# Token stage of a metaformer layer: x added by accumulating DMAs, a ring of four token-major pairs, pooling one step later

## The chip, the cores and the metric

The kernel runs on the 8 cores of one Trainium2 chip, each of which works on 32 of the 256 images. Its time is that of the slowest core, in microseconds of the device. A core has the matrix engine (PE, with weight loads PEld), the vector engine (DVE), the scalar engine (ACT), GpSimd (POOL), 16 DMA engines, and SyncE (SP), which here only issues DMAs. Engines run their own queues in order and meet at semaphores.

## The reference

```python
def _ln_c(v, eps=1e-6):        # over the 128 channels of a pixel
...
y = jnp.einsum('bchw,ckh->bckw', _ln_c(x), P)       # per channel, 32 x 32
y = lam[0] * y;  y = jnp.where(y >= 0, y, 0.2 * y)
x = x + batchnorm(y)           # mean and variance over images and pixels
t = x.transpose to (batch, 1024 tokens, 128)
n = _ln_t(t)                   # over the 128 features of a token
logits = n @ gate_w.T + gate_b                      # 64 experts
probs = softmax(logits, axis=tokens)
vals, idx = top_k(probs, 8) over the tokens of each expert
pooled[e] = sum_k vals[k, e] * n[idx[k, e]]
h = gelu(pooled[e] @ weight1[e]);  o = h @ weight2[e]     # with bias rows
out = t + scatter of vals[k, e] * o[e] to token idx[k, e]
```

## The kernel before

The first stages (up to about 757 us) normalise all 256 images over channels, convolve them and collect the statistics of the batch norm. Each core keeps y of its own 32 images in SBUF. The last stages (from about 1027 us) load the experts' weights, compute the expert outputs, load back the masks of all pairs from m_dram and store the result.

Between them lies the token stage, which the change is about. It takes the 32 images as 16 pairs (NP = 16) in a software pipeline: run_phase2 calls step2(p, ...) for p from -2 to 17 on every engine, and flags say which parts of which pair a step holds: `first` works on pair p+2, `early` on p+1, `mid` on p, `late` and `last_` on p-1 and p-2. Each engine has its own step2 and runs its parts in the order in which they are written. Per pair:

- turn_y (DVE, L940, two per pair): y of an image is brought back to pixel order, written to slot(n). scaled_y (ACT, L760): the batch norm's scale and bias. add (POOL, L1114): x1 = slot(n) + x. The x comes through a ring of three buffers xb (load_xb, SP, L405).
- turn_x1 (PE, L551): eight 128 x 128 transposes into the PSUM banks pst. copy_x1 (ACT, L767): copied into x1t, a ring of three pairs. stats (DVE, L949): variance of each token; then a small tensor_scalar (L955). rstd (POOL, L1106): power of -0.5 into r2.
- logits (PE, L559) into the banks psm; the multiplication by r2 (DVE, L970) writes ls; eight turns of ls (PE, L569) into pslt; the maximum of 8 (DVE, L976) and two small operations (L978, L980); two exponentials (ACT, L776, L777).
- match_replace (DVE, L964) and a subtraction (POOL, L1120) give m, the eight largest probabilities per expert, which SP stores (store_m, L409). Eight turns of m (PE, L587) into pst; the multiplication by r2 (DVE, L993) writes mt; the pooling (PE, L598) is mt times x1t; three small operations (ACT, L793 to L798), one turn (PE, L579) and a copy into pooled (ACT, L786).

On DVE a step holds, in order: match(p-1), ls(p), max(p), statistics and variance of image 0 of p+1, turn_y of image 0 of p+2, statistics and variance of image 1, turn_y of image 1, mt(p-1), reciprocal(p). On PE: turns of ls(p), turn_x1 of p+1 image 0, small turn, turn_x1 image 1, turns of m(p-1), logits(p+1), pooling(p-1). pst serves both images of turn_x1 in turn, and the turns of m.

SP's queue holds load_xb, store_m, the bias rows and the weight loads in one order. A weight load waits for the pooling whose x1t, or the step whose buffer, it overwrites (load_w1, load_w2).

Of the kernel before, what the change touches and what calls it, by code (L numbers as in the profile page):

```python
# [9 lines left out]
ALU = mybir.AluOpType  # L10
# [40 lines left out]
XB = 3  # L51
# [43 lines left out]
def metaformer_program(nc, own_x, own_tiles, rest_tiles, conv_p, lam, gamma, beta, gate_w, gate_b,  # L95
# [4 lines left out]
    with ExitStack() as ctx:  # L100
# [96 lines left out]
        xb = [carve(HW), carve(HW)]  # L197
        xb_at = cut["w"]
        xb.append(carve(HW))
# [87 lines left out]
        xb_here = [sem(f"xb_here{i}") for i in range(XB)]  # L287
# [3 lines left out]
        x1_sum = sem("x1_sum")  # L291
# [61 lines left out]

        def run_phase2(step, start):
            for p in range(start, NP + 2):
                step(p, first=p + 2 < NP, early=0 <= p + 1 < NP, mid=0 <= p < NP, late=1 <= p <= NP, last_=p >= 2)

        @block.sync
        def _(sp):
# [40 lines left out]
            def load_xb(n):  # L400
                if n >= XB:
                    wait_for(sp, x1_sum, n - XB + 1)
                else:
                    wait_normed(sp, GPC * (CHUNKS - 1) + 1)
                sp.dma_start(xb[n % XB], own_x[n, :, :]).then_inc(xb_here[n % XB], 16)  # L405

# [4 lines left out]
            def load_w1(g):  # L411
                if g == 0:
                    wait_for(sp, pool_ready, NP - 2)
                elif g == 1:
                    wait_for(sp, x1_sum, B)
# [16 lines left out]

            for n in range(XB):
                load_xb(n)
            for q in range(NP):
                for n in (2 * q + XB, 2 * q + XB + 1):
                    if n < B:
                        load_xb(n)
                if q == NP - 1:
                    wait_for(sp, x1_sum, B)  # L440
                    sp.dma_start(b1_rows[0:E, :], weight1[:, P, :]).then_inc(bias_here, 16)
                    sp.dma_start(b2_rows[0:E, :], weight2[:, HID, :]).then_inc(bias_here, 16)
                if q >= 1:
                    store_m(q - 1)
# [44 lines left out]
        def _(pe):  # L489
# [52 lines left out]
            psm = banks(4, 2).rearrange("p (k m) -> p k m", k=8)  # L542
            pslt = banks(6, 2)

            def step2(p, first, early, mid, late, last_):
                def turn_x1(q, b):

                    wait_for(pe, x1_sum, 2 * q + b + 1)
                    wait_for(pe, tx_copied, 2 * q + b)
                    for k in range(8):  # L550
                        last = pe.transpose(pst[:, k, :], slot(2 * q + b)[:, k * P:k * P + P], ident[:, :])  # L551
                    last.then_inc(tx_ready, 1)

                def logits(q, b):

                    wait_for(pe, ls_done, q)
# [6 lines left out]

                if mid:
# [6 lines left out]
                if early:  # L571

                    wait_for(pe, mt_taken, p - 1)
                    turn_x1(p + 1, 0)
                if last_:

                    wait_for(pe, pl_done, p - 1)
                    wait_for(pe, pt_taken, p - 2)
                    pe.transpose(pspt, pl, ident[:, :]).then_inc(pt_ready, 1)  # L579
                if early:  # L580
                    turn_x1(p + 1, 1)
                if late:

                    wait_for(pe, m_ready, p)
                    wait_for(pe, tx_copied, 2 * p + 4 if early else 2 * NP)
# [3 lines left out]
                if early:  # L589
                    logits(p + 1, 0)  # L590
                    logits(p + 1, 1)
                if late:

                    wait_for(pe, mt_taken, p)
                    wait_for(pe, pl_done, p - 1)
                    for k in range(8):
                        for b in range(2):
                            last = pe.matmul(psy[b * E:b * E + E, 0:P], mt[:, k, b * E:b * E + E],  # L598
                                             x1t[(p - 1) % 3, b][:, k, :], start=(k == 0), stop=(k == 7))
                    last.then_inc(pool_ready, 1)  # L600
# [71 lines left out]
        def _(act):  # L672
# [79 lines left out]
            pst = banks(2, 2)  # L752
            pslt = banks(6, 2)

            def step2(p, first, early, mid, late, last_):
# [6 lines left out]
                def copy_x1(q, b):  # L762
                    wait_for(act, tx_ready, 2 * q + b + 1)

                    wait_for(act, pool_ready, q - 2)
                    wait_for(act, tx_stats, 2 * (q - 2))
                    act.activation(x1t[q % 3, b].rearrange("p k c -> p (k c)"), pst, ACT.Copy).then_inc(tx_copied, 1)  # L767

                if early:
                    copy_x1(p + 1, 0)  # L770
                if mid:
# [6 lines left out]
                if early:  # L778
                    copy_x1(p + 1, 1)
                if first:  # L780
                    scaled_y(p + 2, 0)
                if first:
                    scaled_y(p + 2, 1)
                if last_:
                    wait_for(act, pt_ready, p - 1)
                    act.activation(pooled[:, :, 2 * (p - 2):2 * (p - 2) + 2].rearrange("p e b -> p b e"),  # L786
                                   banks(1, 1)[:, 0:P].rearrange("p (b e) -> p b e", b=2), ACT.Copy).then_inc(pt_taken, 1)
                if late:

                    wait_for(act, pool_ready, p)  # L790
                    wait_for(act, inv_ready, p)
                    wait_for(act, pt_ready, p - 1)
# [382 lines left out]
```

## Time and profile before

| | |
|---|---|
| median of 3 runs | 1215.42 us (1214.68 to 1215.8) |
| profiled execution | 1206.63 us; span of its slowest core 1205.1 us |
| spans of the 8 cores | 1195.0 to 1205.1 us |
| busy over the span | DVE 76%, POOL 64%, ACT 64%, PE 54% |
| chain that ended last | PE 26%, issue 26%, POOL 15%, DVE 11%, ACT 10%, DMA 8% |
| mean granted PE clock, slowest core | 0.663 |

The shares are means over stages with different limits, so they don't tell what bounds the token stage; the rows below are read from that stage. PEclk is the clock that PE was granted, as a part of 2.4 GHz. "idle before" an instruction is the time in which its engine stood still ahead of it, with the instruction that released it. Rows give the start in us from the start of the span, then the duration.

### The profile page before, as it was taken

Reading aid. Unit: us, or ns where it says so; the run is one execution under the profiler, and the core shown is the slowest. Engines: PE = TensorE matmul, PEld = TensorE weight load, DVE = VectorE, ACT = ScalarE, POOL = GpSimd, SP = SyncE. Lnnn points to the kernel's source line nnn. Section 1 sums busy time; section 2 is a strip of 40 time slices with the busy share of each in tenths; the row PEclk is TensorE's granted clock in tenths of the full one; section 3 lists DMA queues with packets and bytes.
Section 4 is the critical chain, followed back from the end, with each engine's and each line's share of the span. In section 5 each row is a group of like instructions: output and inputs, shape, how many; then the busy total and the mean of one; then the engine's idle time right before and its main releaser. Section 6 shows DMA issues by size and latency. Waiting matters only on the chain.

```text
span 1205.1 us, 49088 instructions; the slowest of 8 cores (1195.0 to 1205.1 us)
## 1 busy us (share of the span) xinstructions
PE 654.6 (54%) x19593; PEld 495.1 (41%) x19593; DVE 915.4 (76%) x2116; ACT 765.2 (64%) x1560; POOL 774.6 (64%) x1713
## 2 busy tenths in 40 slices
PE   0055555564554554555454657365666666777373
PEld 0044434443443443344333445355655556343221
DVE  4889999999998997988987985577888774111075
ACT  2588989989988997897897996344444442100010
POOL 3798898998898887888887990456667664000000
PEclk9998555555555555555555555568888888877698
DMA  8966465547537636536436510123333325999999
GB/s 236 327 199 196 146 236 212 182 174 266 182 144 258 210 133 226 187 108 261 171 126 218 194 69 5 53 71 106 106 106 106 106 89 163 297 319 319 313 326 343
DMA packets 70128, 225.53 MB, mean 187 GB/s; under 512 B 4300, under 2 KB 8268, under 8 KB 69772
## 3 DMA queue, kind: packets, MB, share of 16 engines
q1 hardware_dynamic: 62764, 204.55, 50.1%
q10 hardware_dynamic: 7136, 17.83, 4.2%
q8 instruction: 156, 2.56, 0.9%
q14 instruction: 72, 0.59, 0.2%
HBM read 196.15 MB, written 26.08 MB: 184 GB/s over the span
## 4 chain that ended last, share of the span: by engine, by line
PE 26%; issue 26%; POOL 15%; DVE 11%; ACT 10%; DMA 8%; ACTq 1%; SPq 1%; DVEq 0%; POOLq 0%
PE ps L509 15%; POOL arena_g L1066 11%; DMA arena_w<-weight 5%; ACT arena_g L727 5%; DVE arena_w L949 3%; PE ps L598 3%; DMA arena_g<-rest_tiles 2%; DVE arena_s L872 2%; PE ps L569 2%; PE ps L666 1%; ACT arena_w L767 1%; PE ps L551 1%; ACT arena_w L693 1%; DVE arena_s L901 1%; DVE arena_w L993 1%
## 5 line engine op out<-in xcount | busy, mean ns | idle before, releaser
L509 PE MATMUL ps<-arena_g,arena_w 32*32 32x128 f32 x16384 | 378.2, 411 | 324.5 <-issue 269.9
L509 PEld LDWEIGHTS ps<-arena_g,arena_w 32*32 32x32 f32 x16384 | 291.1, 135 | 411.3 <-issue 383.7
L1066 POOL TENSOR_SCALAR arena_g<-arena_w,arena_s 128x128 f32<-128x128 f32 x538 | 237.2, 460 | 7.5 <-POOL arena_s L1058 7.3
L1066 POOL TENSOR_SCALAR arena_g<-arena_g,arena_s 128x128 f32<-128x128 f32 x538 | 238.2, 463 | 4.1 <-POOL arena_s L1058 4.1
L901 DVE BATCH_NORM_STATS2 arena_s<-arena_w 128x6 f32<-128x512 f32 x392 | 239.9, 671 | 0.2 <-issue 0.2
L693 ACT ACTIVATE arena_w<-ps 128x2048 f32<-128x2048 f32 x112 | 185.3, 1654 | 68.0 <-PE ps L509 61.4
L872 DVE BATCH_NORM_STATS2 arena_s<-arena_w 128x6 f32<-128x256 f32 x512 | 169.8, 408 | 10.2 <-DMA arena_w<-rest_tiles 10.2
L872 DVE BATCH_NORM_STATS2 arena_s<-arena_g 128x6 f32<-128x256 f32 x512 | 169.6, 408 | 8.3 <-DMA arena_g<-rest_tiles 8.3
L727 ACT ACTIVATE arena_g<-arena_w,arena_s 128x128 f32<-128x128 f32 x418 | 167.6, 484 | 7.3 <-POOL arena_s L1058 7.3
L727 ACT ACTIVATE arena_g<-arena_g,arena_s 128x128 f32<-128x128 f32 x418 | 167.8, 486 | 5.9 <-POOL arena_s L1058 5.9
L1114 POOL TENSOR_TENSOR arena_g<-arena_g,arena_w 128x1024 f32<-128x1024 f32 x31 | 73.4, 2366 | 26.6 <-ACT arena_g L760 24.6
L1106 POOL TENSOR_TENSOR arena_w<-arena_w,neg_half 128x8 f32<-128x8 f32 x32 | 52.9, 1652 | 53.6 <-DVE arena_w L955 53.6
L760 ACT ACTIVATE arena_g<-arena_g,bn 128x1024 f32<-128x1024 f32 x31 | 38.4, 1240 | 56.6 <-DVE arena_g L940 56.6
L940 DVE STREAM_TRANSPOSE arena_g<-arena_g 128x1024 f32<-128x1024 f32 x31 | 64.2, 2071 | 0.1
L821 ACT ACTIVATE arena_s<-ps 128x512 f32<-128x512 f32 x16 | 9.6, 598 | 84.5 <-PE ps L622 84.5
L598 PE MATMUL ps<-arena_w 128*64 128x128 f32 x512 | 42.7, 336 | 36.1 <-DVE arena_w L993 36.1
L1028 DVE COPY arena_w<-ps 128x128 f32<-128x128 f32 x16 | 4.7, 292 | 75.1 <-PE ps L642 72.9
L880 DVE RECIPROCAL arena_s<-arena_s 128x32 f32<-128x32 f32 x64 | 22.3, 349 | 50.7 <-ACT arena_s L676 50.4
L949 DVE BATCH_NORM_STATS2 arena_w<-arena_w 128x6 f32<-128x256 f32 x128 | 45.3, 420 | 12.5 <-ACT arena_w L767 12.5
L598 PEld LDWEIGHTS ps<-arena_w 128*64 128x64 f32 x512 | 38.7, 176 | 38.0 <-issue 38.0
L767 ACT ACTIVATE arena_w<-ps 128x1024 f32<-128x1024 f32 x32 | 32.7, 1023 | 31.7 <-PE ps L551 31.2
L1048 POOL TENSOR_SCALAR arena_s<-arena_s 128x32 f32<-128x32 f32 x64 | 14.6, 228 | 57.0 <-DVE arena_s L880 53.4
(130 smaller groups left out, 1042.5 us busy)
## 6 DMA issues: line engine op xcount, KB each, us to landing
arena_g<-rest_tiles SPq DMA_DIRECT2D x28, 2048.0 KB, 15.1
arena_w<-rest_tiles SPq DMA_DIRECT2D x27, 2048.0 KB, 9.6
arena_w<-weight SPq DMA_DIRECT2D x32, 1024.0 KB, 12.7
arena_w<-own_x SPq DMA_DIRECT2D x32, 512.0 KB, 5.0
out<-arena_g ACTq DMA_DIRECT2D x31, 512.0 KB, 10.8
arena_w<-own_tiles SPq DMA_DIRECT2D x4, 2048.0 KB, 8.8
arena_g<-own_tiles SPq DMA_DIRECT2D x4, 2048.0 KB, 12.5
m_scratch<-arena_w SPq DMA_DIRECT2D x16, 512.0 KB, 3.0
```

The lines of the kernel that those rows point to most:

```text
L509: last = pe.matmul(half[S * j:S * j + S, w * 512 + b * COLS:w * 512 + (b + 1) * COLS], pw[rows, j * QUADS + q, :], z[g % 2][rows, :, :, (4 ...
L598: last = pe.matmul(psy[b * E:b * E + E, 0:P], mt[:, k, b * E:b * E + E], x1t[(p - 1) % 3, b][:, k, :], start=(k == 0), stop=(k == 7))
L693: act.activation(evicted(m)[:, :, 0:cut_at], half[:, :, 0:cut_at], ACT.Prelu, alpha=NEG_SLOPE).then_inc(v_done, 1)
L727: last = act.activation(home(n)[:, k, :, :], raw(n)[:, k, :, :], ACT.Identity, bias=ln_nmr[i][:, s:s + 1], scale=ln_r[i][:, s:s + 1])
L767: act.activation(x1t[q % 3, b].rearrange("p k c -> p (k c)"), pst, ACT.Copy).then_inc(tx_copied, 1)
L872: last = dve.bn_stats(st[:, s:s + 2, :].rearrange("p k t -> p (k t)"), raw(GI * u + b)[:, k:k + 2, :, :].rearrange("p k q j -> p q j k"))
L901: dve.bn_stats(y_st[g % 2][:, t, b, :, :].rearrange("p h t -> p (h t)"), src).then_inc(y_dve, 1)
L940: dve.transpose(slot(n).rearrange("p (s a k) -> p a k s", a=WQ, k=KW), y_of(n).rearrange("p (q a k) -> p a k q", k=KW, a=WQ)).then_inc(ty_ ...
L949: last = dve.bn_stats(st[:, k:k + 2, :].rearrange("p k t -> p (k t)"), place[:, k:k + 2, :].rearrange("p k c -> p c k"))
L1066: last = pool.tensor_scalar(home(n)[:, k, :, :], raw(n)[:, k, :, :], ln_r[i][:, s:s + 1], ln_nmr[i][:, s:s + 1], ALU.mult, ALU.add)
L1106: pool.tensor_tensor(r2[q % 3].rearrange("p (k b) -> p b k", b=2)[:, b, :], var2[:, b, :], neg_half[:, 0:8], ALU.pow).then_inc(r_ready, 1)
L1114: pool.tensor_tensor(slot(n), slot(n), xb[n % XB], ALU.add).then_inc(x1_sum, 1)
```

## The change

- x is no longer loaded into xb and added by POOL. POOL issues a DMA per image that adds x from memory to slot(n) in SBUF (accumulate). Its completion is counted in one of four semaphores x1_sum[n % 4]. load_xb and xb go away; SP's queue keeps the stores of m, the bias rows and the weights.
- x1t holds four pairs in place of three. The two images of a pair are turned into two PSUM places, pst and psm, so that the second turn doesn't wait for the first copy.
- The pooling, with its small operations, is done a step later (a flag `later`), and the loop has one more step.
- Order on PE: turn_x1 of p+1 image 0, turns of ls(p), turn_x1 image 1, pooling(p-2), small turn, turns of m(p-1), logits(p+1).
- Order on DVE: match(p-1), ls(p), both turn_y of p+2, max(p), both statistics of p+1, mt(p-1), reciprocal(p). The variance's tensor_scalar moves to POOL, ahead of the power.
- Order on POOL: subtraction, both accumulating DMAs, then variance and power of both images. Order on ACT: copy, scaled_y, copy, scaled_y, exponentials, pooled, small operations.
- The loads of w1 wait for poolings NP - 3 and NP - 2, as their places in SBUF have moved.

```diff
-        for i in (1, 2, 0):
+        for i in (0, 2, 3):
             for b in range(2):
                 x1t[i, b] = carve(HW).rearrange("p (k c) -> p k c", k=8)
...
-            for p in range(start, NP + 2):
-                step(p, first=p + 2 < NP, early=0 <= p + 1 < NP, mid=0 <= p < NP, late=1 <= p <= NP, last_=p >= 2)
+            for p in range(start, NP + 3):
+                step(p, first=p + 2 < NP, early=0 <= p + 1 < NP, mid=0 <= p < NP, late=1 <= p <= NP,
+                     later=2 <= p <= NP + 1, last_=3 <= p)
...
+            psx = [pst, psm]
...
-                    wait_for(pe, x1_sum, 2 * q + b + 1)
-                    wait_for(pe, tx_copied, 2 * q + b)
+                    n = 2 * q + b
+                    wait_for(pe, x1_sum[n % 4], 16 * (n // 4 + 1))
                     for k in range(8):
-                        last = pe.transpose(pst[:, k, :], slot(2 * q + b)[:, k * P:k * P + P], ident[:, :])
+                        last = pe.transpose(psx[b][:, k, :], slot(2 * q + b)[:, k * P:k * P + P], ident[:, :])
...
+                if early:
+                    wait_for(pe, mt_taken, p - 1)
+                    turn_x1(p + 1, 0)
                 if mid:
                     wait_for(pe, ls_done, p + 1)
...
                 if early:
+                    wait_for(pe, ls_done, p + 1)
+                    turn_x1(p + 1, 1)
+                if later:
                     wait_for(pe, mt_taken, p - 1)
+                    wait_for(pe, pl_done, p - 2)
+                    (pooling of pair p - 2)
...
                 if early:
+                    wait_for(pe, tx_copied, 2 * p + 4)
                     logits(p + 1, 0)
                     logits(p + 1, 1)
...
 DVE
-                    wait_for(dve, tx_stats, 2 * q + b + 1)
-                    wait_for(dve, r_ready, 2 * q + b - 1)
-                    dve.tensor_scalar(var2[:, b, :], st[:, :, 2], 1.0 / P, EPS_T,
-                                      ALU.mult, ALU.add).then_inc(v_ready, 1)
...
+                if first:
+                    turn_y(p + 2, 0)
+                    turn_y(p + 2, 1)
                 if mid:
                     wait_for(dve, lt_ready, p + 1)
...
 POOL
+                    wait_for(pool, tx_stats, 2 * q + b + 1)
+                    pool.tensor_scalar(var2[:, b, :], st2[b][:, :, 2], 1.0 / P, EPS_T,
+                                       ALU.mult, ALU.add).then_inc(v_ready, 1)
                     wait_for(pool, v_ready, 2 * q + b + 1)
...
                     wait_for(pool, t_ready, n + 1)
-                    wait_for(pool, xb_here[n % XB], 16 * (n // XB + 1))
-                    pool.tensor_tensor(slot(n), slot(n), xb[n % XB], ALU.add).then_inc(x1_sum, 1)
+                    pool.dma_start(slot(n), own_x[n, :, :], accum_op=ALU.add).then_inc(x1_sum[n % 4], 16)
```

## Rows read from the trace of the kernel before

**Rows 1.** Busy time by stage, slowest core; then PEclk, DMA share, GB/s.
```profile
781.00:797.00 16.00, 8.45 (x88) 7.63 (x88) 11.05 (x22) 7.10 (x8) 8.00 (x5) 0.61 0.18 58
...
843.00:859.00 16.00, 11.58 (x143) 10.58 (x143) 12.70 (x23) 7.24 (x13) 10.94 (x7) 0.81 0.29 100
...
873.70:888.00 14.30, 8.04 (x124) 7.14 (x121) 11.97 (x23) 7.23 (x12) 10.01 (x6) 0.95 0.32 111
...
1040.00:1205.00 165.00, 99.53 (x1000) 50.93 (x990) 51.58 (x61) 14.69 (x30) 0.00 (x0) 0.80 0.99 324
```

**Rows 2.** The instructions of line L970: min/median/max ns, first and last start.
```profile
L970 DVE TENSOR_TENSOR arena_w<-ps,arena_w x16: 1203/1223/1239, 780.9 to 1007.2; 128x1024 f32<-128x1024 f32 x16
```

**Rows 3.** Waits of DVE, 812 to 994 us: total us, times, longest.
```profile
DVE arena_w L975 <- PE ps L569: 15.7, 7, 3.6
DVE arena_w L976 <- PE ps L569: 10.7, 5, 2.7
```

**Rows 4.** Timeline of DVE, one step.
```profile
873.65 1.24 DVE L970 TENSOR_TENSOR arena_w<-ps,arena_w 128x1024 f32<-128x1024 f32 x1
...
876.42 1.23 DVE L976 MAX8 arena_w<-ps 128x8 f32<-128x1024 f32 x1
...
878.02 0.16 DVE L980 TENSOR_TENSOR arena_w<-gate_b_col,arena_w 128x1 f32<-128x1 f32 x1
878.42 1.43 DVE L949 BATCH_NORM_STATS2 arena_w<-arena_w 128x6 f32<-128x256 f32 x4 [0.24 <-ACT arena_w L767]
880.02 0.17 DVE L955 TENSOR_SCALAR arena_w<-arena_w 128x8 f32<-128x8 f32 x1 [0.17 <-DVE arena_w L949]
880.13 2.09 DVE L940 STREAM_TRANSPOSE arena_g<-arena_g 128x1024 f32<-128x1024 f32 x1
...
883.80 2.02 DVE L940 STREAM_TRANSPOSE arena_g<-arena_g 128x1024 f32<-128x1024 f32 x1
885.72 1.18 DVE L993 TENSOR_TENSOR arena_w<-ps,arena_w 128x1024 f32<-128x1024 f32 x1
...
888.10 1.21 DVE L970 TENSOR_TENSOR arena_w<-ps,arena_w 128x1024 f32<-128x1024 f32 x1
```

**Rows 5.** Timeline of POOL, three instructions in a row.
```profile
886.08 1.67 POOL L1106 TENSOR_TENSOR arena_w<-arena_w,neg_half 128x8 f32<-128x8 f32 x1
887.70 2.37 POOL L1114 TENSOR_TENSOR arena_g<-arena_g,arena_w 128x1024 f32<-128x1024 f32 x1
890.01 2.37 POOL L1120 TENSOR_TENSOR arena_w<-arena_w 128x1024 f32<-128x1024 f32 x1
```

**Rows 6.** Timeline of PE: the turns of ls in two steps.
```profile
782.27 1.94 PE L569 MATMUL ps<-ident,arena_w 128*128 128x128 f32 x8 [5.12 <-DVE arena_w L970]
...
875.15 1.06 PE L569 MATMUL ps<-ident,arena_w 128*128 128x128 f32 x8 [0.44 <-DVE arena_w L970]
```

**Rows 7.** Timeline of POOL at the start of the token stage.
```profile
762.50 0.23 POOL L1097 TENSOR_SCALAR bn<-bn 128x1 f32<-128x1 f32 x1 [3.96 <-DVE bn L1008]
762.88 0.58 POOL L1099 TENSOR_TENSOR bn<-bn,neg_half 128x1 f32<-128x1 f32 x1
765.91 2.34 POOL L1114 TENSOR_TENSOR arena_w<-arena_w 128x1024 f32<-128x1024 f32 x1 [2.45 <-ACT arena_w L760]
```

**Rows 8.** Timeline of ACT in the step of rows 4.
```profile
877.29 1.02 ACT L767 ACTIVATE arena_w<-ps 128x1024 f32<-128x1024 f32 x1 [1.13 <-PE ps L551]
...
882.32 1.24 ACT L760 ACTIVATE arena_g<-arena_g,bn 128x1024 f32<-128x1024 f32 x1 [1.56 <-DVE arena_g L940]
```

**Rows 9.** DMA issues in the page (KB each, us to landing); SP's queue.
```profile
arena_w<-own_x SPq DMA_DIRECT2D x32, 512.0 KB, 5.0
...
m_scratch<-arena_w SPq DMA_DIRECT2D x16, 512.0 KB, 3.0
...
863.84 1.22 SPq L405 DMA_DIRECT2D arena_w<-own_x  x2
```

**Rows 10.** Timeline of SP's queue: the first weight loads.
```profile
1009.75 2.29 SPq L422 DMA_DIRECT2D arena_w<-weight  x2
```

More of the change, by code:

```diff
@@ L50 @@
 LNW = GI * KW
-XB = 3
 W1_RING, W2_RING = 3, 3
@@ L196, in metaformer_program @@
         rows_at = cut["w"]
-        xb = [carve(HW), carve(HW)]
-        xb_at = cut["w"]
-        xb.append(carve(HW))
+        carve(HW)
+        for b in range(2):
+            x1t[1, b] = carve(HW).rearrange("p (k c) -> p k c", k=8)
         ex = carve(HW)
@@ L290, in metaformer_program @@
         t_ready = sem("t_ready")
-        x1_sum = sem("x1_sum")
+        x1_sum = [sem(f"x1_sum{i}") for i in range(4)]
         tx_ready = sem("tx_ready")
@@ L431, in load_w2 @@
                     w2_here[g % W2_RING], 16)
[L433 to L444, printed above, removed]
+            for q in range(1, NP):
+                store_m(q - 1)
+            wait_summed(sp)
+            sp.dma_start(b1_rows[0:E, :], weight1[:, P, :]).then_inc(bias_here, 16)
+            sp.dma_start(b2_rows[0:E, :], weight2[:, HID, :]).then_inc(bias_here, 16)
             load_w1(0)
@@ L589, in step2 @@
                 if early:
+                    wait_for(pe, tx_copied, 2 * p + 4)
                     logits(p + 1, 0)
                     logits(p + 1, 1)
[L592 to L600, printed above, removed]
             run_phase2(step2, -2)
@@ L751, in _, with step2 @@
             psy = banks(0, 1)
-            pst = banks(2, 2)
+            psx = [banks(2, 2), banks(4, 2)]
             pslt = banks(6, 2)
-            def step2(p, first, early, mid, late, last_):
+            def step2(p, first, early, mid, late, later, last_):
                 def scaled_y(q, b):
@@ L941, in turn_y, with step2 @@
                               y_of(n).rearrange("p (q a k) -> p a k q", k=KW, a=WQ)).then_inc(ty_ready, 1)
-            def step2(p, first, early, mid, late, last_):
+            def step2(p, first, early, mid, late, later, last_):
                 def stats(q, b):
-                    place = x1t[q % 3, b]
+                    place = x1t[q % 4, b]
                     st = st2[b]
                     wait_for(dve, tx_copied, 2 * q + b + 1)
+                    wait_for(dve, r_ready, 2 * q + b - 1)
                     for k in range(0, 8, 2):
@@ L1000, in _ @@
             dve.wait_ge(y_act, STEPS // 2)
-            step2(-2, first=True, early=False, mid=False, late=False, last_=False)
+            step2(-2, first=True, early=False, mid=False, late=False, later=False, last_=False)
             dve.wait_ge(bn_sum, 1)
@@ L1099, in _, with step2 @@
             pool.tensor_tensor(bn[:, 5:6], bn[:, 4:5], neg_half[:, 0:1], ALU.pow).then_inc(bn_rs, 1)
-            def step2(p, first, early, mid, late, last_):
+            def step2(p, first, early, mid, late, later, last_):
                 def rstd(q, b):
                     wait_for(pool, mt_taken, q - 2)
+                    wait_for(pool, tx_stats, 2 * q + b + 1)
+                    pool.tensor_scalar(var2[:, b, :], st2[b][:, :, 2], 1.0 / P, EPS_T,
+                                       ALU.mult, ALU.add).then_inc(v_ready, 1)
                     wait_for(pool, v_ready, 2 * q + b + 1)
@@ L1120, in step2 @@
                     pool.tensor_tensor(here, ex, here, ALU.subtract).then_inc(m_ready, 1)
+                if first:
+                    add(p + 2, 0)
+                    add(p + 2, 1)
                 if early:
                     rstd(p + 1, 0)
-                if first:
-                    add(p + 2, 0)
-                if early:
                     rstd(p + 1, 1)
-                if first:
-                    add(p + 2, 1)
             run_phase2(step2, -2)
-            pool.wait_ge(x1_sum, B)
+            wait_summed(pool)
             pool.wait_ge(m_ready, NP)
```

74 lines of the change are left out of this document (32 added, 42 removed).

## The prediction, as it was put on record

> **What bounds the kernel now.** I read the table by stage first. The token stage runs from about 757 to 1027 us; behind it the expert and output stages keep the DMA engines 0.99 busy [rows 1] with traffic that the change doesn't touch. So they start earlier or later with the token stage's end, and the forecast is the change of the token stage. In that stage no engine is full: in the step from 873.7 to 888.0 DVE has 11.97 of 14.3 us, PE 8.04, and the DMA engines a third [rows 1]. It is a loop of one pair of images per step, and its beat is the DVE multiplication at L970, call it ls. Sixteen of them start from 780.9 to 1007.2 us, 15 steps of 15.1 us on average [rows 2].
>
> Next the waits: over 12 steps DVE stands 15.7 + 10.7 = 26.4 us waiting for L569, the eight turns of ls on PE [rows 3], 2.2 us a step. Nothing is queued between ls and the maximum that needs those turns. The timeline of one step shows the rest [rows 4]: ls at 873.65, max at 876.42 after 1.53 of idle, its two small operations to 878.18, statistics 878.42, the variance at 880.02, y turned at 880.13 and 883.80, mt multiplied at 885.72, next ls at 888.10. DVE is the path, with two kinds of holes: the wait for L569 and 0.17 before each variance, which waits for its own statistics. POOL comes next: a power takes 1.67, an add 2.37, the subtraction for m 2.37 [rows 5]. PE's eight turns last 1.06 at 2.4 GHz and 1.94 at 1.2 GHz [rows 6], so a step at a lower clock has the longer hole.
>
> **The new step, walked.** Zero is the start of ls(p). Neighbours on DVE overlap by 0.1 (883.80 + 2.02 against 885.72 [rows 4]).
> *DVE:* ls to 1.2; both turns of y now stand here, 1.1 to 3.2 and 3.1 to 5.2. PE starts the turns of ls 0.25 behind it (874.89 to 875.15 [rows 4, 6]), 1.5 to 2.6, so they lie under the turns of y. Max 5.1, small operations to 6.8 (1.76 from the start of max [rows 4]), both statistics 6.8 to 9.7 (1.43 each), mt at 9.7, and 2.4 later (885.72 to 888.10) the next ls: 12.1. This is the floor by DVE: 14.45 less 1.53 less twice the variance and its wait (0.28 each) less 0.24 before the statistics.
> *POOL:* the variance moves here. Its price is not in a row of this stage; the nearest is the pair at 762.50 and 762.88 [rows 7], a small tensor_scalar of 0.23 whose waiting successor starts 0.38 after it. Statistics 0 end at 8.25, POOL answers 0.15 later, 8.4; variance and power take 0.38 + 1.6 = 2.0 for each image, so 10.4 and 12.4, and ls(p+1) can't start before 12.5. POOL's chain now sets the step, 0.4 over DVE's floor. The subtraction at L1120 (2.37 [rows 5]) runs from 0 to 2.4. It delays nothing: PE wants it behind the pooling, ACT at 6.9.
> *ACT and the issues:* y0 is turned at 3.2, scaled by 4.5 (1.24 [rows 8]), so POOL issues the first accumulating DMA at 4.7. Image 1 of the next pair is turned on PE 2.4 to 3.5, copied 4.5 to 5.5 (1.02, when ACT is done with y0), y1 scaled by 6.75, second issue at 7.0. The exponential waits for 6.8 and is done by 8.3, before the match at 10.9.
> *PE:* turns of ls, turn of image 1, pooling of p-2, its small turn, turns of m, logits: 8.0 us of work [rows 1] without a long wait, done at 8.6 at the high clock, where mt wants the turns of m at 9.5 and ls the logits at 12.3. About 3 us of slack; a step at clock 0.81 had 11.58 us of PE work against 8.04 at 0.95 [rows 1], so this slack is used up, not passed, at the clocks of most steps. I charge 0.2 a step for it: 12.7.
>
> **Two prices that the trace doesn't show.** *Issue I* of a DMA on POOL. From below 0.6 (SP issues two in 1.22 [rows 9]), from above 2.37, the add it replaces. Up to 1.4 it is hidden: 7.0 + 1.4 is when the variance starts. I take 1.2, nearer to SP's. At 2.37 the first variance starts at 4.7 + 2 x 2.37 = 9.4, a step of 13.6.
> *Landing L*, from issue to semaphore. A load of 512 KB takes 5.0, a store of 512 KB from SBUF 3.0 [rows 9]; the accumulate must do both the read of x and the read of its destination, so 8.0 if they don't overlap. I take 8.0; from below 5.0, from above twice the load, 10.0, with the DMA engines a third busy and so no bound. Inside the loop: landing at 4.7 + L lets image 0 of pair p+2 be turned (0.2 + 0.9), then the turns of ls(p+1) (1.1 + 0.2), max(p+1) at 7.1 + L, and ls(p+2) 7.4 later. So two steps are at least 14.5 + L, and L is free up to 10.5.
> The Trainium skill, "DMA: Bandwidth & Descriptors", section "Anatomy of one DMA", fits a DMA from GpSimd with 2.0 us plus bytes over 436 GB/s, which for 512 KB is 3.2 us (an estimate by that page); no run here shows it, and by it the sum would be 5 us lower in the prologue alone.
>
> **The sum.** Prologue: today y(0) is added 765.9 to 768.25 [rows 7], and ls(0) starts at 780.9. Then: issued 765.9, landed 773.9, turned at the low clock until 776.0 (1.94), copied 777.2. ACT holds y of pair 1 behind that copy: scaled 778.4 and, behind the second copy, 780.7. POOL holds the variances behind those two issues: 782.1, plus 2 x 2.0 = 786.2. Cost +5.3, and 1 us more for each of L. Step 0 at the low clock: copy of image 1 until 7.4, second issue at 8.9, variances from 10.1, 12.5 + 1.7 = 14.2 us. Step 1, where image 0 was turned earlier: copy until 6.4, second issue at 7.9 to 9.1, 13.2. Twelve steps of 12.7: 152.4. The last, without turns of y: DVE would be at 9.7, POOL at 10.2, I take 10.5. Together 190.3 against 226.3: -36.0. Tail: mt(14) waits for PE's turns of m behind the pooling at ls(15) + 5.9 instead of 4.7, so +1; the weight loads are gated by poolings and the last m as before and begin within 1 us of their old place relative to ls(15) (1009.75 [rows 10]). Sum: +5.3 - 36.0 + 1.0 = -29.7. Removed loads (512 KB each, 32 of them) come back as accumulates, so the traffic's effect on the stages around is nothing: the first three loads lay under normalisation, where they cost nothing to remove.
> The profiled execution took 1206.6 us (span 1205.1); the median of the runs is 1215.4, 0.7% more. 1206.6 - 29.7 = 1176.9 in that execution; on the median 1215.4 - 29.7, rounded, **1186 us**.
>
> **Rivals.**
> 1. *POOL pays more for a DMA, I near 2.4 or over.* For it: POOL sets the new step, and the issue is the one operation there without a row. At 2.37 it costs 0.9 x 14 = 12.6: 1199. It gives back the whole step at I = 3.1 (4.7 + 6.2 + 4.1 = 15.0). Chance 0.13.
> 2. *DVE work holds up the making of descriptors.* Second issue at 7.0 lies under statistics 0; if it can't proceed before 8.25 it ends at 9.45 and the step becomes 13.6, also 1199. Against it: POOL's add lasts 2.37 with DVE busy beside it and 2.34 with DVE idle [rows 5, 7]. Chance 0.04. The Trainium skill, "SBUF — State Buffer", section "Who interferes with whom", says GpSimd's descriptor writing is starved by DVE instructions in a two-port mode, which copies and tensor_scalars can enter; the change takes the only tensor_scalars of the step, at L955, off DVE, so by that rule this rival is weaker, not stronger.
> 3. *The accumulate is slow (other side).* Place: landing of image 0 against its turn on PE, in front of the turns of ls, so DVE waits at max again. Step (14.5 + L)/2. With the prologue's 1 us for each of L, the balance 14 x (15.1 - 7.25 - L/2) + 2.7 = L - 1.7 is at L = 14.3. At L = 18 a step is 16.25: 14 x 1.15 = 16 lost and 16 in the prologue, less 3 in the last step: about 1245. For it: nothing here shows an accumulate's rate. Against: 14.3 is nearly three times the plain load with idle DMA engines. Chance 0.07.
> 4. *PE falls to 1.2 GHz and binds.* A step then has four sets of turns of 1.94, logits 3.7, pooling 3.7, 0.3: 15.5 us. Gain gone, prologue and tail remain: 1215 + 14 x 0.4 + 6.3 - 2.7 = 1225. For it: the first step was granted 0.61. Against: the steps after it, with 8.0 to 11.6 us of PE work, were granted 0.81 and 0.95 [rows 1], and the new step has the same work in less time. Chance 0.04.
> 5. *It does nothing*: DVE's hole is only moved, for instance because the turn of image 1 or the copy in front of it arrives late and the statistics wait. They want the copy at 8.25 and it is there at 5.5; 2.7 us would have to go missing. Within 0.2%: chance 0.03. Small delays of that kind that halve the gain (1200): 0.07.
>
> **How the numbers follow.** Main case 0.62: 1186, its own range 1175 (DVE's floor of 12.1 in place of 12.7, 8 less; L = 5, 3 less) to 1197 (clock worse, I between 1.4 and 2). The cases at 1199 and 1200 hold 0.24. Range 1173 to 1203. 0.2% (2.4 us) is about what a measurement of this kernel can tell from no change. Faster 0.86, same 0.03, slower 0.11 (rivals 3 and 4).
>
> **What would show it.** DVE no longer waits for L569, its turns of y stand right behind ls, and the sixteen ls are 12.5 to 12.8 apart; POOL's power is the releaser of ls; the first ls starts about 5 us later and the last 31 us earlier; the DMAs on POOL's queue land in 5 to 10 us, and PE doesn't wait for them behind pair 0. Wrong: the variances start over 1.4 us behind the second issue's start (rival 1); DVE waits for L569 with PE waiting for the DMA (3); PE clock 0.6 in the steady steps (4).

## The result and the profile after

Over six runs each, the changed kernel took 1185.31 us and the kernel before 1215.61 us (medians): 30.3 us less, ratio 0.9751 with a 95% interval of 0.9722 to 0.9781. A second series of the same two kernels, made with the experiments, gave 0.9753 (0.9731 to 0.9776).

The stage table shows where the time went. It comes from the profiled execution of each kernel, mean over the eight cores. The limits are the first scaling of y on ACT, the first and the last start of ls (the multiplication by r2 on DVE), and the first product of the experts' stage. The changed kernel was profiled twice.

| us | to the first scaling | to ls(0) | ls(0) to ls(15) | to the experts | to the end | span |
|---|---|---|---|---|---|---|
| before | 756.7 | 16.4 | 227.1 | 19.6 | 180.6 | 1200.5 |
| changed, first profile | 761.9 | 20.1 | 192.8 | 20.3 | 184.3 | 1179.5 |
| changed, second profile | 755.3 | 20.1 | 192.4 | 21.4 | 181.3 | 1170.5 |

The first profile has 5 us more ahead of the token stage and 4 more behind it; the second, of the same kernel, has neither. So that belongs to the execution, not to the change. The three token columns repeat within 1.1 us: +3.7, -34.5, +1.2, together -29.6.

The same instruction as in [rows 2], now at L958, on the slowest core of the second profile (min/median/max ns, first and last start), and below it what DVE waited for ahead of it:

```profile
L958 DVE TENSOR_TENSOR arena_w<-ps,arena_w x16: 1223/1225/1226, 782.5 to 974.4; 128x1024 f32<-128x1024 f32 x16
its engine sat idle before it (us, times) until:
  POOL arena_w L1095: 15.9, 16
```

Before, DVE's waits were for the turns of ls [rows 3]. Now ls itself waits, all 16 times, for POOL's power. The total is 1.0 us each on average, but the first wait alone is 5.2; the waits of the steady steps are 0.6 to 0.8. One step of DVE in the first profile answers to [rows 4]:

```profile
867.61 1.23 DVE L958 TENSOR_TENSOR arena_w<-ps,arena_w 128x1024 f32<-128x1024 f32 x1 [0.58 <-POOL arena_w L1095]
868.75 4.36 DVE L932 STREAM_TRANSPOSE arena_g<-arena_g 128x1024 f32<-128x1024 f32 x2
872.99 1.25 DVE L967 MAX8 arena_w<-ps 128x8 f32<-128x1024 f32 x1
...
874.78 2.75 DVE L942 BATCH_NORM_STATS2 arena_w<-arena_w 128x6 f32<-128x256 f32 x8
877.45 1.21 DVE L979 TENSOR_TENSOR arena_w<-ps,arena_w 128x1024 f32<-128x1024 f32 x1
...
880.53 1.22 DVE L958 TENSOR_TENSOR arena_w<-ps,arena_w 128x1024 f32<-128x1024 f32 x1 [0.59 <-POOL arena_w L1095]
```

Both turns of y stand behind ls, and max follows with no wait. From ls to ls are 12.92 us. POOL's queue in the same step (the answer to [rows 5]):

```profile
872.74 0.92 POOL L1102 DMA_DIRECT2D arena_g<-own_x  x1 [2.99 <-ACT arena_g L752]
874.99 0.86 POOL L1102 DMA_DIRECT2D arena_g<-own_x  x1 [1.32 <-ACT arena_g L752]
876.38 0.20 POOL L1092 TENSOR_SCALAR arena_w<-arena_w 128x8 f32<-128x8 f32 x1 [0.53 <-DVE arena_w L942]
876.72 1.66 POOL L1095 TENSOR_TENSOR arena_w<-arena_w,neg_half 128x8 f32<-128x8 f32 x1
878.38 0.19 POOL L1092 TENSOR_SCALAR arena_w<-arena_w 128x8 f32<-128x8 f32 x1
878.71 1.64 POOL L1095 TENSOR_TENSOR arena_w<-arena_w,neg_half 128x8 f32<-128x8 f32 x1
```

The issues take 0.92 and 0.86 and end before the first variance starts. The chain is DVE's statistics, then POOL's variances and powers, then ls: the two engines share the step. Variance and power take 2.0 for each image, and ls starts 0.18 behind the second power. The page's rows on queues and issues (KB each, us to landing) give the median landing, 5.9 us (5.4 to 7.3 over the issues of that core), beside the 5.0 of the plain load in [rows 9]:

```profile
q0 software_dynamic: 4608, 16.78, 8.2%
...
arena_g<-own_x POOLq DMA_DIRECT2D x31, 512.0 KB, 5.9
```

### The profile page after: what moved, and what is told of

It reads as the page before. It is cut to its first block, busy times and chain, and to the rows that moved or that the text cites. A ratio compares the mean times of both kernels' runs of the same rounds, so it can differ in the third digit from the quotient of the medians.

```text
span 1188.0 us, 48958 instructions; the slowest of 8 cores (1173.8 to 1188.0 us)
## 1 busy us (share of the span) xinstructions
PE 645.0 (54%) x19593; PEld 489.9 (41%) x19593; DVE 912.8 (77%) x2084; ACT 760.5 (64%) x1560; POOL 734.1 (62%) x1745
## 4 chain that ended last, share of the span: by engine, by line
issue 28%; PE 23%; POOL 14%; ACT 11%; DMA 10%; DVE 9%; ACTq 1%; SPq 1%; DVEq 0%; POOLq 0%
PE ps L497 17%; DMA arena_w<-weight 7%; POOL arena_g L1052 7%; ACT arena_g L719 6%; POOL arena_w L1095 3%; DMA arena_g<-rest_tiles 2%; ACT arena_w L685 2%; DVE arena_s L864 2%; PE ps L658 2%; DVE arena_g L932 1%; DVE arena_g L1018 1%; PE ps L561 1%; DVE arena_w L967 1%; PE ps L540 1%; DVE arena_s L893 1%
## 5 line engine op out<-in xcount | busy, mean ns | idle before, releaser
L864 DVE BATCH_NORM_STATS2 arena_s<-arena_w 128x6 f32<-128x256 f32 x512 | 169.7, 408 | 10.5 <-DMA arena_w<-rest_tiles 10.5
L1102 POOL DMA_DIRECT2D arena_g<-own_x x31 | 27.6, 891 | 77.4 <-ACT arena_g L752 75.5
L540 PE MATMUL ps<-ident,arena_g 128*128 128x128 f32 x248 | 45.5, 345 | 28.2 <-DMA arena_g<-own_x 18.2
L540 PEld LDWEIGHTS ps<-ident,arena_g 128*128 128x128 f32 x248 | 39.0, 183 | 30.2 <-issue 30.2
## 6 DMA issues: line engine op xcount, KB each, us to landing
out<-arena_g ACTq DMA_DIRECT2D x31, 512.0 KB, 14.2
```

Source lines behind the costliest of these rows:

```text
L540: last = pe.transpose(psx[b][:, k, :], slot(2 * q + b)[:, k * P:k * P + P], ident[:, :])
L864: last = dve.bn_stats(st[:, s:s + 2, :].rearrange("p k t -> p (k t)"), raw(GI * u + b)[:, k:k + 2, :, :].rearrange("p k q j -> p q j k"))
```

## The experiments

Times of different series differ (the kernel before had medians of 1207 to 1216 us), so kernels are compared by their ratio to the kernel before on the same chip.

| kernel | ratio, 95% interval | to ls(0) | ls(0) to ls(15) | to the experts | to the end |
|---|---|---|---|---|---|
| before | 1 | 16.4 | 227.1 | 19.6 | 180.6 |
| changed | 0.9753 (0.9731 to 0.9776) | 20.1 | 192.4 | 21.4 | 181.3 |
| y_order_undone | 1.0179 (1.0149 to 1.0210) | 19.2 | 247.5 | 21.7 | 181.5 |
| before_y_order | 0.9756 (0.9730 to 0.9781) | 13.9 | 202.1 | 20.0 | 181.6 |
| variance_on_dve | 0.9728 (0.9699 to 0.9757) | 19.5 | 191.9 | 21.1 | 180.4 |
| stats0_first | 0.9641 (0.9614 to 0.9669) | 18.4 | 182.6 | 21.0 | 181.1 |
| pooling_back | 0.9764 (0.9744 to 0.9784) | 20.3 | 195.7 | 20.2 | 180.8 |
| quarter_issues | one run | 24.4 | 230.8 | 20.8 | 181.6 |
| early_loads | 0.9767 (0.9751 to 0.9782) | 20.4 | 192.6 | 21.3 | 180.9 |
| both | 0.9664 (0.9642 to 0.9686) | 18.5 | 182.1 | 20.5 | 182.0 |
| pool_adds | 0.9895 (0.9871 to 0.9919) | 14.2 | 218.7 | 20.3 | 181.0 |
| pool_adds_stats0 | 0.9656 (0.9631 to 0.9680) | 14.8 | 186.4 | 21.6 | 182.1 |

**The order of y undone in the changed kernel.** Everything else of the change stays.

```diff
 DVE, changed kernel
-                if first:
-                    turn_y(p + 2, 0)
-                    turn_y(p + 2, 1)
                 if mid:
...
                     dve.max(mx8, pslt).then_inc(max_done, 1)
...
                 if early:
                     stats(p + 1, 0)
+                if first:
+                    turn_y(p + 2, 0)
+                if early:
                     stats(p + 1, 1)
+                if first:
+                    turn_y(p + 2, 1)
```

On ACT both scalings of y stand behind the exponentials again, and POOL has the first variance and power ahead of its first DMA, as in the kernel before.

> Undoes one part of the change: the two turns of y go back between and behind the statistics on DVE, with ACT's and POOL's order to match; accumulating DMAs, ring of four, later pooling and the variance on POOL stay. Theory (the turns of y cover DVE's wait for the turns of ls): the wait comes back, and because the second accumulate is now issued late, its landing delays PE's turn of the next pair in front of the turns of ls. A step of 14 to 15 us in place of 13.0, so 1185 plus 14 to 28: 1199 to 1213, near the kernel before. Rival (the gain is the add taken off POOL, and the variance taken off DVE): the step stays at 13.0 to 13.3 and the time at 1185 to 1190.

Measured 1.0179, slower than the kernel before, with a step of 247.5 / 15 = 16.5. The direction is the theory's, the size was missed. PE on the slowest core (in a timeline row: start, duration, engine, line, operation, and in brackets the idle time before it and what ended it):

```profile
882.58 1.94 PE L540 MATMUL ps<-ident,arena_g 128*128 128x128 f32 x8 [6.14 <-DMA arena_g<-own_x]
884.31 1.91 PE L561 MATMUL ps<-ident,arena_w 128*128 128x128 f32 x8
```

POOL in the same step:

```profile
876.81 0.93 POOL L1103 DMA_DIRECT2D arena_g<-own_x  x1 [1.72 <-ACT arena_g L752]
...
893.57 0.92 POOL L1103 DMA_DIRECT2D arena_g<-own_x  x1 [1.75 <-ACT arena_g L752]
```

And DVE:

```profile
880.36 1.25 DVE L957 TENSOR_TENSOR arena_w<-ps,arena_w 128x1024 f32<-128x1024 f32 x1
886.43 1.23 DVE L963 MAX8 arena_w<-ps 128x8 f32<-128x1024 f32 x1 [4.82 <-PE ps L561]
```

The accumulate is issued at 876.81 and has landed at 882.58. Only then PE turns image 0 and, behind it, ls; DVE waits 4.8 us for max. The next pair's issue, at 893.57, hangs through y's turn and scaling on that max: 16.8 us on. I had missed that PE, after 6 us of standing, does both turns at 1.94 us: the low clock costs 1.8 more here. So the rest of the change, the accumulating DMAs with the later pooling and the variance on POOL, is a loss of 1.8% without the new order of y. The runs don't split that loss between its parts.

**The order of y alone, in the kernel before.** No accumulating DMA, no fourth pair, the pooling where it was.

```diff
 DVE, kernel before
+                if first:
+                    turn_y(p + 2, 0)
+                    turn_y(p + 2, 1)
                 if mid:
...
                     dve.max(mx8, pslt).then_inc(max_done, 1)
...
                 if early:
                     stats(p + 1, 0)
-                if first:
-                    turn_y(p + 2, 0)
                 if early:
                     stats(p + 1, 1)
-                if first:
-                    turn_y(p + 2, 1)
```

The queues that follow from it: POOL has add(p + 2, 0), the two powers, add(p + 2, 1); ACT has scaled_y and copy of image 0, the same of image 1, and then the exponentials.

> The kernel before with the order of y alone: both turns of y between ls and max on DVE, ACT scales each ahead of the copies, POOL adds image 0 ahead of both powers and image 1 behind them. No accumulating DMA, ring of three, pooling as before, variance on DVE. Theory: the order alone gives most of the gain. DVE's floor is 12.6 (12.1 plus two variances), POOL's powers end at 12.0, with some loss at the low clock: a step of 12.8 to 13.4 against 15.1, no dearer prologue, so 24 to 32 us less than before: 1184 to 1192. Rival (the DMA adds are what makes room): POOL's adds hold the powers back, the step stays above 14.3 and the time above 1204.

Measured 0.9756, with intervals that all but coincide with the change's. Its step is longer, 13.5 against 12.8, and its prologue 6 us shorter. Of DVE's waits for the turns of ls one is left between 800 and 980 us, where [rows 3] had twelve with 26.4 us in all:

```profile
DVE arena_w L978 <- PE ps L569: 1.5, 1, 1.5
```

Applied to the kernel before, this reordering of y on DVE, with ACT and POOL following it, gives as much as the whole change: 25.0 us in the steps and 2.5 in the prologue.

**The variance back on DVE.**

```diff
 POOL rstd
-                    wait_for(pool, tx_stats, 2 * q + b + 1)
-                    pool.tensor_scalar(var2[:, b, :], st2[b][:, :, 2], 1.0 / P, EPS_T, ...)
 DVE stats
+                    wait_for(dve, tx_stats, 2 * q + b + 1)
+                    dve.tensor_scalar(var2[:, b, :], st[:, :, 2], 1.0 / P, EPS_T, ...)
```

> The changed kernel with the variance's small tensor_scalar back on DVE. Theory (POOL's chain of variance and power sets the step, 0.4 to 0.8 over DVE's floor): POOL's chain gets 0.4 to 0.7 shorter, DVE's floor 0.5 longer, they meet near 12.6 to 12.8 against 13.0: 3 to 6 us faster or no clear difference, 1179 to 1187. Rival (DVE's own work sets the step, so that each operation on it counts): 0.56 a step more, 9 us slower, 1194.

0.9728, no clear difference, 191.9 against 192.4 from ls(0) to ls(15). In the steady steps DVE's only wait is now the one before its own variance, and ls follows ls at 12.94 (869.49 to 882.43): what POOL's chain loses DVE gains. The move of the variance, by itself, brought nothing that the runs tell.

**The statistics of image 0 ahead of max.**

```diff
 DVE, changed kernel
                     turn_y(p + 2, 1)
+                if early:
+                    stats(p + 1, 0)
                 if mid:
...
                     dve.max(mx8, pslt).then_inc(max_done, 1)
...
                 if early:
-                    stats(p + 1, 0)
                     stats(p + 1, 1)
 POOL
                     add(p + 2, 0)
+                    rstd(p + 1, 0)
                     add(p + 2, 1)
-                    rstd(p + 1, 0)
                     rstd(p + 1, 1)
```

> The changed kernel with the statistics of image 0 ahead of max on DVE, and POOL's order add 0, variance and power 0, add 1, variance and power 1. All operations stay. Theory: POOL's chain begins 1.7 us earlier for image 0 and no longer sets the step, which falls from 13.0 to DVE's floor of 12.1; the prologue gains 1 to 2. 14 x 0.8 + 1.5 = 13 us faster: 1172. Rival (PE or the landing of the DMAs sets the step): step stays at 12.8 to 13.0, no difference.

0.9641: 10 us less from ls(0) to ls(15) and 1.7 in the prologue, as the theory had it, a step of 12.2. Starting POOL's chain earlier shortened the step, with every operation kept: that chain was what set the changed kernel's step. POOL, then DVE, in this kernel:

```profile
878.30 1.67 POOL L1096 TENSOR_TENSOR arena_w<-arena_w,neg_half 128x8 f32<-128x8 f32 x1
880.33 2.37 POOL L1109 TENSOR_TENSOR arena_w<-arena_w 128x1024 f32<-128x1024 f32 x1 [0.36 <-DVE arena_w L952]
```

DVE from one ls to the next:

```profile
880.14 1.23 DVE L958 TENSOR_TENSOR arena_w<-ps,arena_w 128x1024 f32<-128x1024 f32 x1
881.28 4.32 DVE L932 STREAM_TRANSPOSE arena_g<-arena_g 128x1024 f32<-128x1024 f32 x2
885.50 1.39 DVE L942 BATCH_NORM_STATS2 arena_w<-arena_w 128x6 f32<-128x256 f32 x4
886.82 1.22 DVE L969 MAX8 arena_w<-ps 128x8 f32<-128x1024 f32 x1
...
892.37 1.23 DVE L958 TENSOR_TENSOR arena_w<-ps,arena_w 128x1024 f32<-128x1024 f32 x1
```

The power now ends 0.17 ahead of ls, POOL waits 0.36 for DVE's match, and ls has no idle time ahead of it: 12.23 from one to the next, all of it work of DVE (the two small operations, mt and match stand in the cut lines). POOL has little to spare: 0.17 from the end of the power to ls is no more than in the changed kernel.

**POOL's issue cost, dosed.** Each accumulating DMA is issued as four of 32 partitions.

```diff
-                    pool.dma_start(slot(n), own_x[n, :, :], accum_op=ALU.add).then_inc(x1_sum[n % 4], 16)
+                    for r in range(0, P, 32):
+                        pool.dma_start(slot(n)[r:r + 32, :], own_x[n, r:r + 32, :], accum_op=ALU.add).then_inc(x1_sum[n % 4], 16)
```

> The changed kernel with each accumulating DMA issued as four of 32 partitions. The bytes are the same. It doses POOL's issue cost, 0.9 us a DMA. Theory (a cost per issue, and POOL's chain sets the step): 3.6 us per image; the variances start at about 12.1 in place of 8.4, a step of 16 to 17 in place of 13.0, total about 1235. Rival 1 (the cost is in the rows, so a quarter costs a quarter): the step stays below 13.5. Rival 2 (POOL isn't on the path): issue cost 3.6 but the step below 14.

```profile
871.73 6.36 POOL L1103 DMA_DIRECT2D arena_g<-own_x  x8 [2.92 <-ACT arena_g L752]
876.57 1.77 POOL L1092 TENSOR_SCALAR arena_w<-arena_w 128x8 f32<-128x8 f32 x1
878.48 1.66 POOL L1095 TENSOR_TENSOR arena_w<-arena_w,neg_half 128x8 f32<-128x8 f32 x1
```

Eight issues hold POOL for 6.4, 0.8 each, where the whole DMA took 0.9: the cost is per issue, not per row. (The last lies under the span of the variance behind it.) The step was 230.8 / 15 = 15.4 and the one run 1222.2 us. Of DVE's waits (us in total, times, longest) this is the one for the power:

```profile
DVE arena_w L958 <- POOL arena_w L1095: 55.7, 15, 7.8
```

It was 15.9 in the changed kernel. I expected 16 to 17, with 0.9 an issue; at 0.8 the issues end at 5.1 + 6.4 = 11.5 from ls (866.65, 871.73), where the variances started at 8.8, and 12.9 + 2.7 = 15.6 is near the 15.4. It is one run, and its time has no interval.

**The pooling back in its old step.**

```diff
-                     later=2 <= p <= NP + 1, last_=3 <= p)
+                     later=1 <= p <= NP, last_=2 <= p)
 PE
-                                              x1t[(p - 2) % 4, b][:, k, :], start=(k == 0), stop=(k == 7))
...
+                    wait_for(pe, mt_taken, p)
...
+                                              x1t[(p - 1) % 4, b][:, k, :], start=(k == 0), stop=(k == 7))
```

The second block stands behind the logits of pair p + 1.

> The changed kernel with the pooling, its small operations and its turn back in their old step, at the end of PE's order behind the logits; the ring of four stays. Theory: PE wants mt (at 11.1 from the start of ls) for the pooling, then turns image 0 of the next pair and only then ls, at 14.2 at the high clock, where the new ls is ready at 14.3. So nothing is lost at the high clock, and about 1 us in steps with the pooling at the low clock: a step of 13.0 to 13.7, 0 to 10 us slower than the changed kernel, ratio 0.975 to 0.984. Rival (the later pooling is what frees DVE): a step above 14.5, ratio above 0.99.

0.9764: no difference that the runs tell from the change's. From ls(0) to ls(15) it is 3.3 us longer.

**Weights loaded earlier**, alone and together with the statistics' order.

```diff
-            for q in range(1, NP):
+            for q in range(1, NP - 1):
                 store_m(q - 1)
-            wait_summed(sp)
-            sp.dma_start(b1_rows[0:E, :], weight1[:, P, :]).then_inc(bias_here, 16)
-            sp.dma_start(b2_rows[0:E, :], weight2[:, HID, :]).then_inc(bias_here, 16)
+                if q == 1:
+                    sp.dma_start(b1_rows[0:E, :], weight1[:, P, :]).then_inc(bias_here, 16)
+                    sp.dma_start(b2_rows[0:E, :], weight2[:, HID, :]).then_inc(bias_here, 16)
             load_w1(0)
+            store_m(NP - 2)
             load_w1(1)
```

> The changed kernel with SP's queue in another order: the bias rows right behind the first store of m, the first load of w1 ahead of the store of m(14), the second behind it. In the changed kernel these loads begin 4.0 us behind ls(15), as against 2.5 before, and the last stage keeps the DMA engines full. Theory: 1 MB leaves the last stage for the token stage's half-idle DMA engines, and as that stage runs at about 310 to 320 GB/s it gets 3 us shorter, with no change to the token stage: ratio 0.972 to 0.973 where the change has 0.975. Rival: no difference, because the loads of w2 and the last pooling set the start.

> The order of stats0_first and the loads of early_loads together. Theory: the two act in different stages and add up. Against the kernel before 0.964 for the first, and 3 to 4 us (0.3%) for the second: ratio 0.961. Rival (the last stage is as long as its traffic from its first wait on, whatever was loaded ahead): 0.964.

In early_loads the first load of w1 was issued 3.7 us ahead of ls(15) (971.41 against 975.1), where the changed kernel has it 4.0 behind (986.59 against 982.57): 8 us earlier. The second (981.20) came 6.1 us behind ls(15), not earlier, so of the 1 MB that the theory counts the edit moved only a part. The ratios are 0.9767 and 0.9664, neither better than without it, and the last stage lasts 180.9 and 182.0. The forecast gain did not come; what loading both early would do is not shown. That stage lasted 180.4 to 182.1 in every profile but one.

**POOL's adds kept, with the rest of the schedule.** To before_y_order come two PSUM places for the turns of a pair and image 0 turned ahead of the turns of ls (pool_adds), and then the variance on POOL and the statistics of image 0 ahead of max (pool_adds_stats0).

```diff
 PE
+            psx = [pst, psm]
...
-                    wait_for(pe, tx_copied, 2 * q + b)
...
+                if early:
+                    wait_for(pe, mt_taken, p - 1)
+                    turn_x1(p + 1, 0)
...
-                    wait_for(pe, mt_taken, p - 1)
-                    turn_x1(p + 1, 0)
+                    wait_for(pe, ls_done, p + 1)
+                    turn_x1(p + 1, 1)
```

The turns of ls stand between the two blocks. ACT has copy 0, scaled_y 0, copy 1, scaled_y 1.

> The same without the last two: variance on DVE, statistics of image 0 behind max. Beside before_y_order it differs by the two PSUM places and the order of the turns on PE. Theory: in before_y_order ls waited up to 0.5 for the logits, whose turn of image 1 waited 2.2 us for the copy of image 0; with two places that goes, and DVE's floor of 12.6 sets the step: ls(0) to ls(15) 190 to 194 against 202, ratio 0.966 to 0.971. Rival (PE's clock, not the copy, makes the difference): 200 or more, ratio 0.975.

0.9895, and 218.7 us from ls(0) to ls(15) where 190 to 194 was expected. DVE and POOL in one step:

```profile
879.72 1.77 DVE L984 TENSOR_TENSOR arena_w<-arena_w,gate_b_col 128x1 f32<-128x1 f32 x1
881.59 0.16 DVE L986 TENSOR_TENSOR arena_w<-gate_b_col,arena_w 128x1 f32<-128x1 f32 x1
```

```profile
879.11 2.36 POOL L1115 TENSOR_TENSOR arena_g<-arena_g,arena_w 128x1024 f32<-128x1024 f32 x1 [2.11 <-ACT arena_g L763]
```

The small operation behind max, which took 0.16 in all 16 steps of the kernel before, takes 1.77 and ends at 881.49, where POOL's add ends (881.47). Over the 16 steps (count, min/median/max ns):

```profile
L984 DVE TENSOR_TENSOR arena_w<-arena_w,gate_b_col x16: 159/1643/2330, 778.6 to 995.7; 128x1 f32<-128x1 f32 x16
```

In the step shown, from ls at 872.97 to ls at 887.59, 1.6 us of the 14.62 are this and 13.0 are other work of DVE, as in before_y_order (13.3, with 0.36 of the same stretching). There this operation took 0.52 us at the median, as the add, issued earlier against max, ended soon behind its start. The theory erred twice: it had a floor of 12.6, and it did not see where POOL's add would lie, under small operations of DVE with two inputs in SBUF. The two PSUM places and the order on PE were not run apart from ACT's order, which moved the add.

The same with the variance on POOL and the statistics of image 0 ahead of max:

```diff
 DVE stats
-                    dve.tensor_scalar(var2[:, b, :], st[:, :, 2], 1.0 / P, EPS_T,
-                                       ALU.mult, ALU.add).then_inc(v_ready, 1)
...
                     turn_y(p + 2, 1)
+                if early:
+                    stats(p + 1, 0)
...
                     dve.max(mx8, pslt).then_inc(max_done, 1)
...
-                    stats(p + 1, 0)
 POOL rstd
+                    pool.tensor_scalar(var2[:, b, :], st2[b][:, :, 2], 1.0 / P, EPS_T,
+                                       ALU.mult, ALU.add).then_inc(v_ready, 1)
```

> The kernel before with POOL's adds kept (no accumulating DMA, ring of three, pooling in its old step) and the rest of the new schedule: both turns of y behind ls, two PSUM places for the turns of a pair, image 0 of the next pair turned ahead of the turns of ls, variance on POOL, statistics of image 0 ahead of max; POOL: add 0, variance and power of both, add 1. Theory (the order gives the gain, the accumulating DMA is one way of making room on POOL and costs the prologue): POOL has 2.4 x 3 + 2.0 x 2 = 11.1 of work, DVE's floor of 12.1 still sets the step. ls(0) to ls(15) 182 to 188 us, prologue 14 to 15: ratio 0.960 to 0.966. Rival (without the DMAs POOL is too full): a step of 13 or more, ls(0) to ls(15) over 195, ratio over 0.97.

0.9656. With statistics 0 ahead of max the small operation falls behind the add in most steps (0.16 us at the median, 0.51 at most), and the step is 186.4 / 15 = 12.4.

Beside it ran the earlier kernel with the statistics of image 0 ahead of max (stats0_first), without any edit:

> stats0_first once more, on the chip of the two kernels above: ls(0) to ls(15) 182.6, prologue 18.4, ratio 0.964 to 0.966. Theory (accumulate costs the prologue): pool_adds_stats0 is 0 to 4 us faster than this. Rival (the DMAs are needed): it is over 5 us slower.

0.9638 (0.9615 to 0.9662), with 18.5 and 182.9 us. pool_adds_stats0 gains 3.7 us in the prologue and gives back 3.5 in the steps; the intervals overlap. It had been expected 0 to 4 us faster than stats0_first; its median is 3.3 us above. So with its best order the kernel is as fast, within what the runs tell, with POOL's adds as with accumulating DMAs. stats0_first is the fastest of all, 3.6% under the kernel before and 1.1% under the change.

The changed kernel once more, without any edit:

> The changed kernel once more, unaltered. Its profiled execution had its first stages 5 us and its last stage 4 us longer than the other kernels' profiles, with the same instructions there. If that is from execution to execution, the stage in front of the token stage lasts about 755 us here and the last about 181, ratio 0.975; if it belongs to the change, 762 and 184 again.

755.3 and 181.3 us: the longer outer stages of the first profile were its own.

## Why the prediction was right, and where it missed

*The hole.* Turns of y behind ls cover the turns of ls. Shown: no wait of DVE for them is left; undoing this order alone brings a hole of 4.8 us back, longer than the old one as the landing now stands in it, and doing it alone in the kernel before takes the waits away and gives a gain as large as the whole. The prediction priced the edits together and could not say that.

*What sets the new step.* Named as POOL's chain of variance and power, 12.5, and 0.2 for the clock. It is that chain: ls waits for it 16 times, and starting it earlier took the step to 12.2, near the predicted floor of 12.1. In the changed kernel a step with PE at the high clock took 12.92 (867.61 to 880.53), the next, at the low one, 13.08, all outside the 12.5 to 12.8 that the prediction named as its sign. Its charge of 0.2 for the clock was about right; the term that was too small is DVE's stretch from ls to the statistics, 7.2 (867.61 to 874.78) in place of 6.8: two turns of y in a row don't overlap (4.36 together), so max starts 4.24 behind the first rather than 4.0; the rest are hundredths. The variance then starts at 8.77 in place of 8.4.

*The single steps.* Step 0 was forecast at 14.2 and took 12.9 on the slowest core (789.79 to 802.68): image 0 of the next pair was turned earlier than a landing of 8 us allows. Step 1 came as forecast, 13.2. The twelve steady steps took 155.6 for 152.4 (815.89 to 971.45) and the last 11.1 for 10.5. Together 192.8 against 190.3. That the whole forecast, -29.7, met the measured -29.6 is luck in part: the steps gave 34.5 us on the mean of the cores where 36.0 were forecast, and the prologue cost 1.6 less than forecast.

*The two prices without a row.* Issue 0.9 for 1.2. Landing 5.9 for 8.0, the sum of a load and a store. That the read of x and the read of the destination overlap would explain it, but no run shows it. By the prediction's own 1 us for each of L the prologue is +3.2 then; measured +3.7 in place of +5.3. The estimate of 3.2 by the Trainium skill, "DMA: Bandwidth & Descriptors", section "Anatomy of one DMA", was further off than the bound of 5.0 from the plain load; the trace doesn't agree with it for this DMA.

*The tail* was +1.2 on average for +1.0 (+0.7 and +1.8 in the two profiles), and the stages behind it moved with it.

*Rivals.* The dear issue is real as a mechanism, at four issues an image; at one, of 0.9, it is hidden, as forecast up to 1.4. DVE's work didn't hold up the issues: 0.92 and 0.86 beside busy DVE (transposes, max, statistics). The slow accumulate doesn't come about in the new order, since 5.9 is under the 10.5 that it may last; in y_order_undone the landing sits inside one step and is the bound. PE did not fall to the low clock for good: its mean granted clock was 0.87 in the steady steps (changed kernel, first profile; busy us of PE, PEld, DVE, ACT, POOL, granted clock, DMA share, GB/s):

```profile
820.00:960.00 140.00, 101.91 (x1408) 91.55 (x1407) 129.16 (x220) 74.82 (x131) 85.26 (x77) 0.87 0.59 122
```

The sign that PE would not wait for the DMAs behind pair 0 was wrong. PE's waits between 817 and 975 us:

```profile
PE ps L561 <- DVE arena_w L958: 23.0, 13, 2.3
PE ps L540 <- DMA arena_g<-own_x: 14.1, 5, 3.5
```

In 5 of 13 steps PE waited for the landing before it turned image 0. It cost nothing: the turns of ls behind it waited for ls in all 13.

*What would have been lost by the removed add.* No term of the sum stood for it, and it turned out to matter for the order of y: DVE's small operations with two inputs in SBUF stand still under POOL's add.

## What to carry to other kernels

When a step is a chain on one engine with a wait for another's answer, look first for work of that engine that may stand in the wait: this reordering alone was worth as much as the whole change. Then walk the new step for the next chain behind (here POOL's powers) and start that one earlier; it gave another 1.1%. Parts of a change can be worth nothing or less apart from each other, so undo each one by itself before it is copied elsewhere.

## What the runs showed of the hardware

- A tensor_tensor on DVE with both inputs in SBUF stood still under a tensor_tensor of POOL that reads SBUF, until that ended: 128 x 1 elements took 1.64 us at the median and up to 2.33, where they took 0.16 without it. DVE's max and statistics under such adds kept their times (in pool_adds_stats0 1.25 and 1.40 us beside an add from 880.04 to 882.41). The Trainium skill, "SBUF — State Buffer", section "Who interferes with whom", says that a DVE instruction with two SBUF inputs contends with a GpSimd instruction that reads SBUF; the trace agrees, and in the step shown the wait lasts to the end of POOL's instruction.
- An accumulating DMA of 512 KB occupied the 16 DMA engines for 3.0 us (8.2% of 1188 us over 32 of them), where a plain transfer of that size in the token stage of the kernel before took 1.6 (28.3% of 227 us over 41 transfers, loads and stores, nearly all of them of 512 KB, on q1). From issue to landing the difference was only 0.9 us. From ls(0) to ls(15) the mean DMA share rose from 0.29 to 0.55; the stores of m in it landed in 2.6 us, where they took 3.0 before.
- A DMA issued by POOL held POOL for 0.9 us with 128 partitions, and for 0.8 each with 32, eight in a row.
